# A five-pass adjacency kernel on one core: turns two phases behind a row, turn steps paced by room, visits ordered by PSUM banks

## The diff under test

STEPS gave each turn step a fixed number of phases behind `final`; all were cut to the last phase before the row's h is needed. In its place CHAIN names the steps behind the turn, and PACES lists (take, turn, begin, pace): the first entry that fits in the room of the row is taken. Take and turn stand two phases behind where there is room (turn was at one). `middle_visits`, which orders the blocks of passes 2 to 4, counts free PSUM banks instead of a window of open rows. In the prologue PE and DVE no longer wait for all weights and presets; two memsets go from POOL to DVE, u comes in eight loads (two of them ahead of the weights) instead of four, and SP holds its second block until the first x and u are in. The set of blocks and products stays.

```diff
-STEPS = { ... 2: (("turn_h", 0), ("turn", 1), ("copy_h", 2), ("take", 2), ("add", 3), ("stats", 4), ...
-    3: (("turn", 1), ("take", 2), ("split", 3), ("keep", 3), ("outer", 4), ("dots", 5)),
+CHAIN = {
+    1: (("add",), ("stats",), ("root", "grow"), ("split",)),
+    2: (("add",), ("stats",), ("root", "grow"), ("split",), ("stats2",), ("root2", "grow2"), ("split2",)),
+    3: (("split", "keep"), ("outer",), ("dots",)),
+    4: (("split",),),
+    5: (("add",),),
 }
+PACES = ((2, 2, 4, 2.0), (2, 2, 4, 1.0), (1, 1, 3, 1.0), (1, 1, 2, 1.0), (1, 1, 2, 0.5), (1, 1, 2, 0.34), (0, 0, 1, 0.5),
+         (0, 0, 1, 0.25), (0, 0, 0, 0.0))
-WINDOW = {2: 3, 3: 3, 4: 6}
-LATENCY = {1: 14.0, 2: 22.0, 3: 9.0, 4: 9.0}
+RELEASE_US = 7.0
+LATENCY = {1: 10.0, 2: 16.0, 3: 7.0, 4: 6.0}
+BANKS_OF_ROW = {2: (1, 1), 3: (2, 0), 4: (1, 0)}
 def middle_visits(s):
...
-            if len(open_rows) + len(holding) + kept_for_first < WINDOW[s]:
-                candidates.append((i, i))
+        candidates = [(i, c) for i in range(NB) if held[i] for c in left[i] if c in next_ready]
+        candidates += [(i, i) for i in closed[:2]]
...
+            kept = 0 if i == first else whole - held[first]
+            have = free + sum(n for when, n in releases if when <= at)
+            for when, n in sorted(releases):
+                if opens and have < opens + kept and when > at:
+                    at, have = when, have + n
...
-    def needs(self, v):
+    def needs(self, v, squared):
-        return made + ([(v.s, v.j)] if v.paired else [])
+        return made + ([(v.s, v.j)] if v.paired and (squared or v.s < 3) else [])
 def _steps(self):
-            at = [min(w.final + offset, limit) for _, offset in STEPS[w.s]]
+            for take, turn, begin, pace in PACES:
+                if w.final + max(take, begin + int(pace * (len(chain) - 1))) <= limit:
+                    break
+            at += [("take", w.final + take), ("turn", w.final + turn)]
+            for k, names in enumerate(chain):
+                at += [(name, w.final + begin + int(pace * k)) for name in names]
 def _banks(self):
-                if step == ("keep" if done.s == 3 else "take"):
+                if step == "take":
 # SP
+                if v.q == 1:
+                    sp.wait_ge(x_loaded[0], 16)
+                    sp.wait_ge(u_loaded[0], 16)
 # POOL
-            nc.gpsimd.memset(h_raw[:, :, 2, 1, :], 1.0).then_inc(preset, 1)
-            nc.gpsimd.memset(h_whole[:, :, 1, :, 0], 1.0).then_inc(preset, 1)
 # PE
-            pe.wait_ge(ready, 2)
-            pe.wait_ge(preset, 5)
-            pe.wait_ge(weights_loaded, 16 * 5)
+            pe.wait_ge(ready, 4)
+                    if ph.split_no == 0:
+                        pe.wait_ge(preset, 3)
 # ACT
+            load_u(0)
+            load_u(1)
             act.dma_start(w2[:, :], w2_d).then_inc(weights_loaded, 16)
...
+            for k in range(2, NB // 2):
+                load_u(k)
 # DVE
-            dve.wait_ge(preset, 5)
-            dve.wait_ge(weights_loaded, 16 * 5)
+            nc.vector.memset(h_whole[:, :, 1, :, 0], 1.0).then_inc(ready, 1)
+            nc.vector.memset(h_raw[:, :, 2, 1, :], 1.0).then_inc(ready, 1)
```

More of the change, by code:

```diff
@@ L39 @@
 PE_STEPS = ("turn_h", "turn")
[L40 to L43, removed]
-    3: (("turn", 1), ("take", 2), ("split", 3), ("keep", 3), ("outer", 4), ("dots", 5)),
-    4: (("turn", 1), ("take", 2), ("split", 3)),
-    5: (("turn", 1), ("take", 2), ("add", 3)),
-}
+CHAIN = {
[4 more added lines that the diff above has]
+    5: (("add",),),
+}
+PACES = ((2, 2, 4, 2.0), (2, 2, 4, 1.0), (1, 1, 3, 1.0), (1, 1, 2, 1.0), (1, 1, 2, 0.5), (1, 1, 2, 0.34), (0, 0, 1, 0.5),
+         (0, 0, 1, 0.25), (0, 0, 0, 0.0))
 SPLIT_TILES = {1: SPLIT, 2: SPLIT, 3: SPLIT, 4: SPLIT, 5: 2}
-WINDOW = {2: 3, 3: 3, 4: 6}
-TAKE_US = 8.0
-LATENCY = {1: 14.0, 2: 22.0, 3: 9.0, 4: 9.0}
-PAIRED_US = {2: 5.3, 3: 5.3, 4: 3.0}
-DIAGONAL_US = {2: 3.0, 3: 5.3, 4: 3.0}
+RELEASE_US = 7.0
+LATENCY = {1: 10.0, 2: 16.0, 3: 7.0, 4: 6.0}
+PAIRED_US = {2: 5.2, 3: 5.2, 4: 2.95}
+DIAGONAL_US = {2: 3.4, 3: 5.7, 4: 3.4}
+BANKS_OF_ROW = {2: (1, 1), 3: (2, 0), 4: (1, 0)}
 class Visit:
@@ L108, in middle_visits @@
     left = {i: [i] + list(range(i)) for i in range(NB)}
-    begun, t = [], 0.0
+    held = {i: 0 for i in range(NB)}
+    whole = sum(BANKS_OF_ROW[s])
+    free, releases = ACC_BANKS - 2, [(RELEASE_US, 2)]
+    t = 0.0
     while any(left.values()):
[L111 to L116, removed]
-            if len(open_rows) + len(holding) + kept_for_first < WINDOW[s]:
-                candidates.append((i, i))
+        first = min(i for i in left if left[i])
+        closed = [i for i in range(NB) if not held[i]]
+        candidates = [(i, c) for i in range(NB) if held[i] for c in left[i] if c in next_ready]
+        candidates += [(i, i) for i in closed[:2]]
         best = None
         for i, c in candidates:
-            if c != i and c not in next_ready:
+            at = max(t, own_ready[c], next_ready[c] if c != i else 0.0)
+            opens = BANKS_OF_ROW[s][0] if c == i else whole - held[i] if i else 0
+            if c == i == 0:
+                opens = whole
+            kept = 0 if i == first else whole - held[first]
[3 more added lines that the diff above has]
+                    at, have = when, have + n
+            if opens and have < opens + kept:
                 continue
-            at = own_ready[c] if c == i else max(own_ready[c], next_ready[c])
-            key = (max(at, t), i, c != i, c)
+            key = (at, i, c != i, c)
             if best is None or key < best:
                 best = key
+                taken = opens
         at, i, paired, c = best
-        if i not in begun:
-            begun.append(i)
+        free += sum(n for when, n in releases if when <= at) - taken
+        releases = [(when, n) for when, n in releases if when > at]
+        held[i] += taken
         left[i].remove(c)
@@ L134, in middle_visits @@
             next_ready[i] = t + LATENCY[s]
+            releases.append((t + RELEASE_US, held[i]))
     return out
@@ L183, in _phases @@
         for v in self.visits:
-            if held and (v.s > 3 or held.ends_row and (held.s, held.r) in self.needs(v)):
+            if held and (v.s > 3 or held.ends_row and (held.s, held.r) in self.needs(v, not v.plain)):
                 self._add(held, True)
@@ L231, in _steps @@
         for ph in self.phases:
-            for key in self.needs(ph.visit):
+            for key in self.needs(ph.visit, ph.squared):
                 first.setdefault(key, ph.n)
@@ L240, in _steps @@
             assert limit >= w.final, (w.s, w.r, w.final, limit)
-            at = [min(w.final + offset, limit) for _, offset in STEPS[w.s]]
[L242 to L245, removed]
+            chain = CHAIN[w.s]
+            for take, turn, begin, pace in PACES:
+                if w.final + max(take, begin + int(pace * (len(chain) - 1))) <= limit:
+                    break
+            at = [("turn_h", w.final)] if w.s == 2 else []
+            at += [("copy_h", w.final + take)] if w.s == 2 else []
+            at += [("take", w.final + take), ("turn", w.final + turn)]
+            for k, names in enumerate(chain):
+                at += [(name, w.final + begin + int(pace * k)) for name in names]
+            placed.append((w, at))
+            limit = min(limit, w.final + take)
+        for w, at in reversed(placed):
+            for name, n in at:
                 self.phases[n].steps.append((w, name))
@@ L266, in _banks @@
                 if b not in w.bank:
+                    if not free:
+                        free += [(bank, done) for q in self.phases[ph.n:ph.n + 2] for done, step in q.steps
+                                 if step == "take" and done.final < ph.n for bank in held.pop((done.s, done.r), ())]
                     bank, previous = free.pop(0)
@@ L271, in _banks @@
             for done, step in ph.steps:
-                if step == ("keep" if done.s == 3 else "take"):
-                    free += [(b, done) for b in held.pop((done.s, done.r))]
+                if step == "take":
+                    free += [(b, done) for b in held.pop((done.s, done.r), ())]
     def _turned(self):
@@ L343, in build @@
         x_stored = [sem(f"x_stored{k}") for k in range(NX)]
-        u_loaded = [sem(f"u_loaded{k}") for k in range(4)]
+        u_loaded = [sem(f"u_loaded{k}") for k in range(NB // 2)]
         weights_loaded = sem("weights_loaded")
@@ L356, in build @@
         h_ready = sem("h_ready")
-        var_ready = sem("var_ready")
-        std_ready = sem("std_ready")
         x_done = sem("x_done")
@@ L361, in build @@
         dots_ready = sem("dots_ready")
+        var_ready = sem("var_ready")
+        std_ready = sem("std_ready")
         step = sem("step")
@@ L456, in _ @@
             nc.gpsimd.memset(h[:, :, 1, :, 1].bitcast(F32), 0.0).then_inc(preset, 1)
-            nc.gpsimd.memset(h_raw[:, :, 2, 1, :], 1.0).then_inc(preset, 1)
```

(21 more changed lines are left out.)

## The program it belongs to

```python
h = relu(layernorm(x));  x = x + adj @ (h * (u >= 0.1) / 0.9)
h = relu(layernorm(x));  deg = max(adj.sum(1), 1)
x = x + relu(concat([h, adj @ h / deg]) @ W.T)
h = relu(layernorm(x));  x = x + 1 - 0.1 * h - 0.01 * sum(h * (adj @ h), axis=1)
h = relu(layernorm(x));  w = adj * adj
for W_, b_ in three_layers: h = (w @ h) @ W_.T + b_
x = x + h
```

## The kernel as it stood

| what | value |
|---|---|
| median of 3 runs | 3351.92 us (3351.48 to 3353.56) |
| profiled execution, its own time | 3352.98 us |
| its span | 3351.2 us |
| PE busy | 3236.6 us (97%), 11294 matmuls |
| DVE, ACT busy | 2449.2 us (73%), 1958.2 us (58%) |
| mean granted clock of PE | 0.979 |
| DMA | 862.24 MB, mean 257 GB/s |
| x_in load, issue to landing | 5.7 us (median) |

### Profiler output for the unedited kernel

How to read it: one execution, slowest core, us unless ns; L and a number is a source line. 1 busy time by engine, 2 the same in 40 slices (tenths; PEclk the granted TensorE clock), 3 DMA queues, 4 the chain that set the end, 5 groups by cost and what they waited for, 6 DMA issues and landing times. The chain is left out here.

```text
span 3351.2 us, 31889 instructions
## 1 busy us (share of the span) xinstructions
PE 3236.6 (97%) x11294; PEld 2053.0 (61%) x11294; DVE 2449.2 (73%) x3106; ACT 1958.2 (58%) x1379; POOL 129.5 (4%) x185
## 2 busy tenths in 40 slices
PE   7999999999888899999989999999999999999999
PEld 4666655444455566666656666666665666665555
DVE  7766666776777778888866778777886777765554
ACT  2343321100166677777746666666667888888886
POOL 2000000000000000000010000000000000000000
PEclk9999999999999999999989999999999999999999
DMA  8898888888644455555534445544557899999997
GB/s 335 346 343 330 328 319 299 310 298 288 226 171 171 167 187 202 204 200 197 202 127 170 171 167 195 190 178 179 191 203 279 323 342 340 339 372 375 386 375 268
DMA packets 123500, 862.24 MB, mean 257 GB/s; under 512 B 15373, under 2 KB 15822, under 8 KB 20942
## 3 DMA queue, kind: packets, MB, share of 16 engines
q1 hardware_dynamic: 115200, 838.91, 67.7%
q0 software_dynamic: 6912, 18.88, 1.6%
q10 hardware_dynamic: 1230, 2.43, 0.2%
HBM read 851.77 MB, written 8.39 MB: 257 GB/s over the span
## 5 line engine op out<-in xcount | busy, mean ns | idle before, releaser
L825 DVE TENSOR_TENSOR lo<-adj,hi 128x1536 fp32r<-128x1536 f32 (+1 forms) x920 | 1549.6, 1687 | 627.9 <-ACT hi L696 604.8
L511 PE MATMUL ps<-hi,h 128*128 128x512 f32 (+1 forms) x4208 | 1501.9, 484 | 0.1
L696 ACT ACTIVATE hi<-adj 128x1536 fp32r<-128x1536 f32 (+1 forms) x626 | 899.7, 1439 | 857.4 <-PE ps L511 503.9
L511 PEld LDWEIGHTS ps<-hi,h 128*128 128x128 f32 (+1 forms) x4208 | 803.8, 192 | 579.6 <-issue 469.0
L511 PE MATMUL ps<-adj,h_whole 128*128 128x512 f32 (+1 forms) x2112 | 1104.1, 606 | 39.2 <-DVE h L779 39.2
L689 ACT ACTIVATE adj<-adj 128x2048 f32<-128x2048 f32 x528 | 993.6, 1900 | 18.7 <-DMA adj<-adj_in 10.8
L511 PE MATMUL ps<-lo,h 128*128 128x512 f32 (+1 forms) x2624 | 764.5, 396 | 6.4 <-DVE lo L825 4.9
L511 PEld LDWEIGHTS ps<-lo,h 128*128 128x128 f32 (+1 forms) x2624 | 492.8, 189 | 138.2 <-DVE lo L825 21.0
L511 PEld LDWEIGHTS ps<-adj,h_whole 128*128 128x128 f32 (+1 forms) x2112 | 394.9, 192 | 256.7 <-issue 166.1
L511 PE MATMUL ps<-adj,h_raw 128*128 128x512 f32 x816 | 374.0, 594 | 21.4 <-DVE h L779 21.4
L818 DVE TENSOR_SCALAR hi<-adj 128x1536 fp32r<-128x1536 f32 (+1 forms) x294 | 263.9, 898 | 80.7 <-ACT adj L689 57.1
(11 more groups left out here) (88 smaller groups left out, 942.3 us busy)
## 6 DMA issues: line engine op xcount, KB each, us to landing
adj<-adj_in SPq DMA_DIRECT2D x800, 1024.0 KB, 4.9
x_s<-xb POOLq DMA_DIRECT2D x48, 128.0 KB, 4.6
xb<-x_s POOLq DMA_DIRECT2D x48, 128.0 KB, 4.3
xb<-x_in POOLq DMA_DIRECT2D x32, 128.0 KB, 5.7
u<-u_in ACTq DMA_DIRECT2D x4, 512.0 KB, 16.7
out<-xb POOLq DMA_DIRECT2D x16, 128.0 KB, 2.2
wide<-wide_in ACTq DMA_DIRECT2D x1, 128.0 KB
w<-w_in ACTq DMA_DIRECT2D x1, 64.0 KB
```

What stands on the lines that cost most here:

```text
L511: return nc.tensor.matmul(out, st, moving, start=start, stop=False, skip_group_check=True)
L696: nc.scalar.activation(hi[:, z % NH, 0:ph.tiles, :], adj[:, slot, 0:ph.tiles, :], ACT.Copy).then_inc(hi_act, 1)
L825: nc.vector.tensor_tensor(lo[:, z % NH, 0:ph.tiles, :], adj[:, slot, 0:ph.tiles, :], hi[:, z % NH, 0:ph.tiles, :].bitcast(F32), ALU.subtra ...
```

## Expected

The prediction took TensorE to bound the kernel, with 115 us of idle time to win; 8 us at the head, 29 at the turns and 20 at the heads of the passes sum to 57 us, giving 3295 us, range 3275 to 3325.

## Timing with the edit

The edit saved 2.5% of the run time.

The changed kernel takes 3269.48 us (3269.1 to 3270.59), against 3352.43 us for the kernel before in the same session: a ratio of 0.9753, 95% interval 0.9736 to 0.977.

What follows compares the result with a forecast made beforehand.

Steps and rivals of the forecast that it cites:

- The bound: Whole kernel: TensorE bounds it, 3236.6 us busy of 3351.2; the change can win its 115 us idle time and little else.
- three terms: Idle time of PE: 8 us at the head, 29 us at the turns, 20 us at the heads of the passes.
- The turns' idle time: PE's waits at L610 (21.7 us) and L596 (9.4 us): with turn and take both two phases behind, 29 us off.
- PE's start: Head of the kernel: PE starts near 13 us instead of 21.4, 8 us off.
- DVE's two memsets: Head of the kernel: DVE pays two memsets, estimated 4.3 us for 4096 elements from 0.27 us for 256.
- ACT's root: Head of the kernel: first root comes after thirteen loads of about 0.5 us each and the table load, near 9 us.
- The heads of the passes: PE's waits for h, 39 us without the first start: half counted as won, 20 us off.
- the order by PSUM banks: Heads of the passes: opening rows by free banks gives PE more blocks needing no new h; part of the 20 us.
- The rival, ACT late with the hi copies handed to it: Passes 2 and 3: a third of some 250 visits lose 0.8 us, heads win nothing, 3382 us; slower given 0.05.
- nothing is given back to DMA: Whole kernel: none of the 57 us won is lost to DMA, which is half busy in passes 2 and 3.

## Review

### Why the prediction was right in direction and too small

The main cause is the place of the turn and of the steps behind it: PE's turn (the small matmuls on a finished row's sums), which reads a copy that DVE and ACT make, stood one phase (one place in the list of block products that all engines work through) too early. PE idled for it at nearly every row and then ran at half clock. With turn and following steps moved one phase, and nothing else, the third pass fell from 840 to 789 us, of the 780 that the whole change reaches; the third pass makes 60 of the 82 us gained. The whole kernel with only that shift took 3317.51 us (ratio 0.9893, 0.9876 to 0.991), since its second pass grew by 21 us; the full gain needed the rest of the change as well.

- **The bound was the step that failed.** The prediction said that the change could win PE's 115 us of idle time and little else; its three terms, 57 us together, are all idle time. Idle time gave 39.1 us, and the other 43.3 came from a term that it put at nothing: PE's busy time itself fell from 3236.6 to 3193.3 us for the same 11294 matmuls. In the third pass 14 of 15 waits of about 1.4 us at a turn were followed by a stretch at 1.2 GHz, in which, at one turn, six matmuls took 3.34 us instead of 1.96. The sum had 29 us for the turns; in the third pass alone the idle time that went is 19.6 us and the busy time that came back 40.4. That the half clock needs the idle time is shown: with PE busy in it on a tile of zeros, and no turn moved, the granted clock of the pass rose from 0.94 to 0.99 and the pass fell from 840 to 803 us, the kernel to 0.9897 (0.9881 to 0.9914) of its time. The idle time alone is not enough: in the second pass of the changed kernel PE waited 1.41 and 1.37 us within 6 us, with no turn behind, and the clock stayed at 1.00. The table of the kernel before had the sign: a mean clock of 0.979 over 3351 us is an estimated 70 us of full-speed work not done, and the prediction priced none of it.
- **The turns' idle time was sized right** (29 us): 31.1 us of waits at the two dearest turn lines fell to 3.4. But moving the turn alone gives only 0.9936 (0.9921 to 0.9951): instead of PE waiting 21.7 us for DVE in the third pass, DVE waits 21.0 us for the turn (3.6 before), and hi and lo, a block's rounded copy and its remainder, then come late. The prediction had not asked who reads the turn next. Putting the turn alone back in the changed kernel costs 57 us.
- **PE's start came at 14.7 us, not 13:** 6.7 us won instead of 8. DVE began on the first x at 7.55 us, and a variance step that takes 0.17 us elsewhere took 2.23, ending at 10.83 with a memset of POOL (7.99 to 10.81). ACT's root, ready behind its table load at 9.4 us about as forecast, waited 1.45 us for it, which is most of the miss. DVE's two memsets, priced at 4.3 us, took 3.5 and were done before the first x came.
- **The heads of the passes: right waits, wrong reason, no net gain of idle time.** Waits for h outside the start fell by 30.6 us, from 39.2 to 8.6. The prediction counted 20 us, and named the order by PSUM banks first. With the old order put back the kernel takes 3267.95 us against 3269.48, so the order gives nothing that can be measured. The short paces (steps packed into fewer phases where a row has little room) are the likely reason: with the steps merely shifted the second pass grew from 793 to 814 us, and with paces and the old order its waits for h were 10 us. But that run kept other parts of the change too, and none took the paces alone away. Meanwhile PE's waits for lo, hi and squared blocks rose from 4.9 to 39.7 us, 34.4 of them in the second pass, which got only 8 us shorter.
- **The rival, ACT late with the hi copies handed to it (3382 us), did not come true.** ACT did take 35 hi copies more, but in the third pass PE waited only 1.1 us for hi and lo. Whether they add to PE's waits in the second pass, 18.1 us for lo and 7.2 for hi, was not tried.
- **That nothing is given back to DMA** held as far as PE's waits show. The last pass is 2.8 us longer, but PE waits for no load in it: at its end PE waits twice 0.69 us for a copy of ACT (once 0.75 in the kernel before), and between 3255 and 3259 us its clock is 0.57.

The Trainium skill's page "TensorE: Matmul & The Clock Gate", section "What's actually happening", says that the array's clock is set by how busy PE has recently been and has two levels. The traces agree on the two levels and on idle time counting: 0.71 around a wait of 1.45 us, 1.00 around the same turn (1718 to 1728 us) with the wait filled. But a smaller share of busy time does not by itself mean a lower clock here: PE was busy 8.55 of the 10 us between 1720 and 1730 at 0.71, and 6.83 of 10 us at 1.00 in the changed kernel's second pass.

### What to carry to other kernels

Price a short wait of PE by the granted clock of the stretch and not by its length: here the 19.6 us of idle time that went from one pass had brought 40 us of slower matmuls, and filling the gaps with useless matmuls already won 35 us. Waits as long elsewhere cost no clock, so look at each kind of wait by itself. When a step is moved to end a wait, move its readers as well, or the wait only changes engines; and where a row has no room, count the shift again: it cost 21 us there. A mean clock below 1 in a table is time to be looked for before the sum is made.

### What was not expected of the hardware

Idle gaps of only 1.4 us, each with the 24 small matmuls of a turn right behind it, at rows 18 to 86 us apart, were followed by a half-clock stretch at 14 of 15 turns in the third pass (0.66 between 1745 and 1755 us, 1.00 between 1755 and 1758). Seven matmuls on zeros, 1.68 us, in the gap held the clock. Gaps as long between other matmuls did not bring it down. In the second pass of the changed kernel, in order of time and as a window:

```profile
1066.43 0.96 PE L540 MATMUL ps<-lo,h 128*128 128x512 f32 x3 [1.41 <-DVE lo L860]
...
1070.33 0.96 PE L540 MATMUL ps<-lo,h 128*128 128x512 f32 x3 [1.37 <-DVE lo L860]
```

```profile
1060.00:1070.00 10.00, 6.83 (x23) 3.97 (x22) 9.48 (x25) 5.24 (x5) 0.00 (x0) 1.00 0.29 105
```

Between 1050 and 1160 us the clock stays at 1.00. So at the turns the fall goes with the wait and the small matmuls behind it together; no run took the small matmuls away.

DVE's 4-element variance step took 2.23 us instead of 0.17 while POOL's memset ran, and ended within 0.02 us of it. The Trainium skill's page "SBUF — State Buffer", section "Who interferes with whom", says that a DVE instruction in one of its two-port modes and a GpSimd instruction cannot hold the pair of ports they share at the same time: whichever comes second waits for the whole of the other. The trace agrees in the wait, but it does not show DVE's mode, and no run here took the memset away. DVE's step just before, beside the same memset, kept its 0.38 us.
